# Values stored three slots sooner, fill reordered, twelve places for query spills instead of four, later first pieces, read-index product at tile 29

### What does this kernel compute?

```python
x = x + einsum('bct,bcd->bdt', x, w0[cond])                  # layer 0
q, k, v = x @ Wq.T, x @ Wk.T, x @ Wv.T                        # layer 1: per batch row b
q, k = rope(rms(q) * gain_q, pos), rope(rms(k) * gain_k, pos)  # pos = kv_len + channel
k_blocks, v_blocks = scatter(new k, new v by block_table, slot, offset)
k_all, v_all = k_blocks[block_table], v_blocks[block_table]
scores = where(pos - 128 < key position <= pos, q @ k_all * SCALE, -inf)
x = x + softmax(scores) @ v_all @ Wo.T
x = x + einsum('bct,bcd->bdt', x, w2[subj])                  # layer 2
x = x + (x @ W3.T + (x @ A[adapt].T) @ B[adapt].T * s[adapt]) # layer 3
```

### What does the change do?

Six edits, all in the order of work or in where it waits:

- The read-index product stands behind tile 29 instead of 25.
- Query tiles 2 and 3 are no longer spilled: they are copied straight to the two places `qs` from which VectorE reads. The other 28 tiles pass through twelve places instead of four: four in `end_room`, four in `xin` and four in `v_room`, the last four only once the residual spills from there have landed.
- ScalarE's first pieces of group 0 stand behind query tile 3 (the 20th copy) instead of tile 23 (the 16th). VectorE makes the first half of the penalty compare before its own first pieces, the second half in slot 1; TensorE waits for the halves apart.
- The first store of values stands inside the loop of query spills, at the 26th query, behind a wait for the gather of group 0; the load of group 0's values and the store of group 1 follow behind the spills, ahead of the residual loads.
- The refill of group 2 stands in slots 2 and 3 instead of 0 and 1, the gather that follows it in slot 4; the old blocks for group 3 are fetched in slot 0, once the first store has landed.
- In the slots, a store of values stands at the end of slot 8m+5 for group m+2, instead of slot 8m for group m+1: three slots sooner.

The diff, cut to its core:

```diff
-        spilled = [n for n in QUERIES if n >= 2]
+        spilled = [n for n in QUERIES if n >= 4]
         def q1_tile(n):
-            return q1s[n] if n < 2 else q1s[2 + spilled.index(n) % 4]
+            if n < 4:
+                return q1s[n] if n < 2 else qs[n - 2]
+            u = spilled.index(n) % SPILLS
+            return q1s[2 + u] if u < 4 else xin[u - 4][:, :] if u < 8 else x1s[u - 8]
...
         def pieces_in_slot(k, by_slot):
-            if k in (0, 1):
-                return 0, (2 * k, 2 * k + 1)
+            if k in (2, 3):
+                return 0, (2 * (k - 2), 2 * (k - 2) + 1)
...
             settled()
+            band(0)
             first_pieces(0)
...
+                if k == 1:
+                    band(1)
...
-            for i in range(2):
-                fetch_old(i, rd_idx[0:ROWS, 0, i + 2:i + 3])
+            fetch_old(0, rd_idx[0:ROWS, 0, 2:3])
...
+                if k == 0:
+                    pool.wait_ge(s_vst[0], 16)
+                    past_waits()
+                    fetch_old(1, rd_idx[0:ROWS, 0, 3:4])
+                if k == 4:
+                    pool.wait_ge(s_gnew[0], 16)
+                    gather_new(0, 2, 16)
...
             for i, n in enumerate(QUERIES):
-                if n >= 2:
+                if n >= 4:
                     sp.wait_ge(s_qc, i + 1)
-                    sp.dma_start(q_d[n, :, :], q1_tile(n)).then_inc(s_qsp[spilled.index(n) % 4], 16)
+                    sp.dma_start(q_d[n, :, :], q1_tile(n)).then_inc(s_qsp[spilled.index(n) % SPILLS], 16)
+                if i == 25:
+                    sp.wait_ge(s_gnew[0], 16)
+                    store_values(0, 0)
+            sp.wait_ge(s_vst[0], 16)
+            load_values(0, 0)
+            sp.wait_ge(s_gnew[1], 16)
+            store_values(1, 1)
...
-                    if k % 8 == 0:
-                        sp.wait_ge(s_gnew[i], 16 * fills + 16)
...
+                if k % 8 == 5 and k > 0 and k // 8 + 2 < NG:
+                    grp = k // 8 + 2
+                    sp.wait_ge(s_gnew[grp % 2], 16 * (it + grp // 2) + 16)
+                    past_waits()
+                    store_values(grp % 2, 2 * it + grp)
...
-                if n >= 2 and spilled.index(n) >= 4:
-                    act.wait_ge(s_qsp[spilled.index(n) % 4], 16 * (spilled.index(n) // 4))
+                if n >= 4 and spilled.index(n) >= SPILLS:
+                    act.wait_ge(s_qsp[spilled.index(n) % SPILLS], 16 * (spilled.index(n) // SPILLS))
+                if n >= 4 and 8 <= spilled.index(n) < SPILLS:
+                    act.wait_ge(s_spill[spilled.index(n) - 8], 16 * (NT // 4))
...
-                if n == 23:
+                if n == 3:
                     first_pieces(0)
...
-                if n == 25:
+                if n == 29:
                     pe.wait_ge(s_wtc, 5)
                     pe.wait_ge(s_dset, mark["reads"])
```

More of the change, by code:

```diff
@@ L244, in cond_resid_kernel @@
         s_scat_mid, s_scat_end = sem("tokens_out_8_to_23"), sem("tokens_out_24_to_31")
-        s_qsp = [sem(f"q_out{i}") for i in range(4)]
+        s_qsp = [sem(f"q_out{i}") for i in range(SPILLS)]
         s_gold = [sem(f"old_in{i}") for i in range(2)]
@@ L761, in _, with band @@
                     reads_out()
+            def band(half):
+                tiles = slice(NT // 2 * half, NT // 2 * half + NT // 2)
+                dve.wait_ge(s_pen1, NT // 2 * half + NT // 2)
+                v.tensor_scalar(pens[:, tiles, :], pens[:, tiles, :], (WINDOW / 2.0) ** 2, None, ALU.is_gt).then_inc(s_pen, 1)
             rope_step(None, NT // 2 - 1)
@@ L771, in _ @@
             first_pieces(1)
-            for half in range(2):
-                tiles = slice(NT // 2 * half, NT // 2 * half + NT // 2)
-                dve.wait_ge(s_pen1, NT // 2 * half + NT // 2)
-                v.tensor_scalar(pens[:, tiles, :], pens[:, tiles, :], (WINDOW / 2.0) ** 2, None, ALU.is_gt).then_inc(s_pen, 1)
             def copy_keys(it, k):
@@ L821, in slot @@
                 for n in rope_tiles(k, 0):
-                    dve.wait_ge(s_q[n % 2], 16 * (2 * it + n // 2))
+                    if k < 4:
+                        dve.wait_ge(s_qc, QUERIES.index(n) + 1)
+                    else:
+                        dve.wait_ge(s_q[n % 2], 16 * (2 * it + n // 2) - 16)
                     rotate_queries(it, n, (0,))
@@ L1041, in _, with store_values, load_values @@
                     sp.dma_start(w2_d, wpick[1][:, :]).then_inc(s_pickw[1], 16)
+            def store_values(i, g):
+                sp.dma_start(v_d[g, :, :].rearrange("(r o) c -> r o c", o=BLOCK), new[i][0:ROWS, :, 1, :]).then_inc(s_vst[i], 16)
+            def load_values(i, g):
+                by_key = v_d[g, :, :].rearrange("(f w o c) d -> o w f (c d)", f=GB, w=W, c=2)
+                for o in range(HB):
+                    sp.dma_start(vg[i][W * o:W * o + W, :, :, :].rearrange("p f c d -> p f (c d)"), by_key[o]).then_inc(s_vin[i], 16)
             for u in range(2):
@@ L1045, in _ @@
             for i, n in enumerate(QUERIES):
[L1046 removed]
+                if n >= 4:
                     sp.wait_ge(s_qc, i + 1)
[L1048 removed]
+                    sp.dma_start(q_d[n, :, :], q1_tile(n)).then_inc(s_qsp[spilled.index(n) % SPILLS], 16)
[6 more added lines that the diff above has]
+            store_values(1, 1)
+            for u in range(SPILLS):
+                sp.wait_ge(s_qsp[u], 16 * len(spilled[u::SPILLS]))
             for u in range(4):
[L1050 removed]
                 sp.wait_ge(s_spill[u], 16 * (NT // 4))
[L1052 to L1053 removed]
             for u in range(4):
```

28 lines of the change are left out of this document (11 added, 17 removed).

### What did one profiled run look like?

How to read it: one execution, slowest core, us unless ns; L and a number is a source line. 1 busy time by engine, 2 the same in 40 slices (tenths; PEclk the granted TensorE clock), 3 DMA queues, 4 the chain that set the end, 5 groups by cost and what they waited for, 6 DMA issues and landing times.

```text
span 531.7 us, 15926 instructions
## 1 busy us (share of the span) xinstructions
PE 416.2 (78%) x5302; PEld 338.6 (64%) x5302; DVE 339.5 (64%) x1156; ACT 319.5 (60%) x1018; POOL 160.2 (30%) x180
## 2 busy tenths in 40 slices
PE   2566897967753439985997987999799899899996
PEld 1355786855531327774776776777677777677774
DVE  7865699624136127782787776777588788787541
ACT  3357674648431526754776686676676777766761
POOL 5200555460041302531323333243233333312000
PEclk9998998889775557997999999999899999999999
DMA  7998775394375746775686786867768769657400
GB/s 191 387 299 312 204 242 183 130 239 119 118 158 134 144 116 149 150 207 104 166 176 144 193 182 175 178 135 184 158 161 217 155 162 241 154 159 147 72 22 22
DMA packets 87755, 90.25 MB, mean 170 GB/s; under 512 B 22459, under 2 KB 83675, under 8 KB 84992
## 3 DMA queue, kind: packets, MB, share of 16 engines
q1 hardware_dynamic: 69744, 49.57, 38.5%
q0 software_dynamic: 9600, 32.21, 23.2%
q10 hardware_dynamic: 8376, 8.03, 4.6%
HBM read 79.20 MB, written 35.39 MB: 216 GB/s over the span
## 4 chain that ended last, share of the span: by engine, by line
DMA 33%; PE 31%; DVE 11%; SPq 8%; issue 8%; ACT 7%; ACTq 1%; DVEq 0%
DMA values_by_group<-new 23%; PE bank L1460 6%; DMA q_spill<-end_room 5%; SPq L1078 3%; PE bank L1496 3%; PE bank L1449 3%; PE score_banks L1399 3%; PE bank L1430 3%; DMA xin<-in_x_dram 3%; PE bank L1364 2%; DMA blocks_room<-q_spill 2%; PE score_banks L1478 2%; PE score_banks L1350 2%; ACT pT_room L1251 2%; PE bank L1450 1%
## 5 line engine op out<-in xcount | busy, mean ns | idle before, releaser
L1242 ACT ACTIVATE p_room<-score_banks,nmax 128x176 f32<-128x176 f32 x256 | 100.9, 400 | 69.8 <-DVE nmax L791 56.2
L917 POOL TENSOR_TENSOR rms<-rms,halfpow 128x8 f32<-128x8 f32 x30 | 54.7, 1824 | 188.1 <-DVE rms L598 188.0
L1460 PE MATMUL bank<-ident,p_room 128*88 128x128 f32 x512 | 84.2, 288 | 27.5 <-ACT pT_room L1251 20.4
L1251 ACT ACTIVATE pT_room<-bank 88x512 f32<-88x512 f32 x128 | 75.5, 590 | 18.1 <-PE bank L1460 17.2
L791 DVE TENSOR_REDUCE nmax<-score_banks 128x2 f32<-128x352 f32 x128 | 61.0, 518 | 38.8 <-PE score_banks L1478 38.4
L1460 PEld LDWEIGHTS bank<-ident,p_room 128*88 128x88 f32 x512 | 53.3, 127 | 45.1 <-issue 23.3
L1279 ACT ACTIVATE new<-old 88x512 f32<-88x512 f32 x56 | 34.8, 626 | 34.0 <-DMA values_by_group<-new 33.7
L1242 ACT ACTIVATION_READ_ACCUMULATOR p_room<-score_banks,nmax 128x1 f32 x256 | 50.8, 198 | 0.0
L1496 PE MATMUL bank<-pT_room,blocks_room 88*32 88x64 f32 x1024 | 23.9, 234 | 25.3 <-ACT norm L1261 22.7
L1496 PEld LDWEIGHTS bank<-pT_room,blocks_room 88*32 88x32 f32 x1024 | 18.0, 117 | 35.1 <-ACT pT_room L1251 24.1
L783 DVE COPY blocks_room<-bank 128x352 f32<-128x352 f32 x64 | 33.0, 515 | 10.7 <-PE bank L1425 10.5
(11 more groups left out here) (247 smaller groups left out, 923.0 us busy)
## 6 DMA issues: line engine op xcount, KB each, us to landing
values_by_group<-new SPq DMA_DIRECT2D x16, 704.0 KB
blocks_room<-values_by_group SPq DMA_DIRECT2D x64, 88.0 KB
v_room<-values_by_group SPq DMA_DIRECT2D x64, 88.0 KB
xin<-in_x_dram SPq DMA_DIRECT2D x32, 128.0 KB
x_spill<-v_room SPq DMA_DIRECT2D x32, 128.0 KB
written_blocks<-new ACTq DMA_DIRECT2D x2, 2048.0 KB, 6.9
xin<-x_spill SPq DMA_DIRECT2D x32, 128.0 KB
out_dram<-end_room SPq DMA_DIRECT2D x32, 128.0 KB
```

What stands on the lines that cost most here:

```text
L917: pool.tensor_tensor(out=rms[:, i, 2, :], in0=rms[:, i, 1, :], in1=halfpow[:, :], op=ALU.pow).then_inc(s_rstd, 1)
L1242: last = a.activation(pex[:, k // 2 % 2, g, :], ps_u[half][:, i, 0:KEYS], ACT.Exp, bias=nmax[:, k // 2 % 2, g:g + 1], accum_out=rsum[:, k ...
L1251: a.activation(pT[:, 2 * half:2 * half + 2, :, :].rearrange("p g c r -> p (g c r)"), ps_t[0:HK, :], ACT.Copy).then_inc(s_ptc, 1)
L1460: last = turn_over(ps_t[0:HK, at:at + 128], pex[:, (k // 2 - 1) % 2, 2 * half + i, HK * c:HK * c + HK], ident[:, :])
```

### How fast was the old version?

| | |
|---|---|
| time, median of 3 runs | 533.43 us (529.5 to 533.53) |
| profiled execution | 534.09 us, its span 531.7 us |
| TensorE busy | 416.2 us (78%) |
| VectorE, ScalarE, GpSimd busy | 339.5, 319.5, 160.2 us |
| moved by DMA | 90.25 MB, mean 170 GB/s |
| mean granted TensorE clock | 0.92 |

### What did the forecast say?

The prediction took ScalarE's refills waiting 33.7 us for the store of values, mainly before step 8, as what a change can shorten; later, TensorE's work nearly bounds. Gains of 29 + 9 + 9 = 47 us from 534.09 gave 487 us, range 470 to 505.

### Did it help?

New time over old: 0.911, so faster.

The changed kernel takes 489.90 us (median of 4 runs, 482.49 to 495.24), the kernel before 532.79 us on the same chip (529.5 to 533.53). The ratio is 0.911 with a 95% interval of 0.901 to 0.921; a second measurement of it gave 490.92 us and 0.919 (0.914 to 0.925). So the change is worth about 42 us by the medians and 8 to 9%, 43 to 47 us, by the ratios; the prediction was 487 us, 470 to 505.

What follows compares the result with a forecast made beforehand.

Steps and rivals of the forecast that it cites:

- First query copy: End of key projection: product at tile 29 saves VectorE's 5.8 us idle time; copy moves from 104.19 to 98.4 us.
- End of the queries: Query stage: twelve places remove spill waits of 7.2 and 2.3 us; end at 136 us, bounds 135 and 142.
- Gathers and store 0: Start: gather of group 0 near 121 us, of group 1 about 134; first store of values at about 132.
- Store of group 1: Start: issued about 147 us, lands at 155 to 165; refill waits 0 to 5 us, 5 taken.
- Steps 8 to 24: After the start: the 6.62 us refill wait goes with the store three slots sooner; 9 us taken of 9.5.
- The loop: Later score steps: the remaining 5.3 us of store waits go, worth 11.7 us; 9 taken, from 0 to 12.
- The price of 2.2 us for a us of wait: Loop: a 1.91 us wait made a step 8.93 us instead of 4.76, so a wait costs 2.2 times itself.
- the bound of 1.1 us on what could still be seen: Loop: with seven slots of slack, only a 17.8 us landing could still cause a wait, by 1.1 us at most.
- Queries 2 and 3 not spilled: Query stage: two spills and two loads go away, part of the queries ending at 136 us.
- Half the gain taken back by transfers: Rival, 27%: queue limits the start, store of group 1 costs 8.29 us, loop gives 4 of 9; 503 us.
- The refill waiting for old blocks: Loop rival: earlier store slows old blocks; 5% slower, 559 us at 2.5 us a refill; 6% partial, 507 to 528.
- Neither of the others: Rivals: fuller gain, 476 us or a little below (10%); store still in slot 8m, waits move to gather, 530 us (2%).

Runs made afterwards that it cites:

- the two edits of that order: Kernel before with the stores of groups 0 and 1 right behind the last query spill and the loop's store in slot 8m+5: 502.82 us, ratio 0.951.
- four places: Changed kernel with four spill places for queries again instead of twelve: 493.97 us (before 531.39), ratio 0.930.
- the kernel before with only its first two stores moved: Kernel before with the stores of groups 0 and 1 right behind the last query spill, ahead of waits and loads: 511.38 us (before 532.81).
- first store behind spills: Changed kernel with the first store of values behind all query spills instead of at the 26th query: 490.92 us (before 529.57).
- refill in slots 0 and 1: Changed kernel with the refill of group 2 back in slots 0 and 1: 490.95 us (before 531.39).
- store 1 first: Changed kernel with SyncE's store of group 1's values ahead of the load of group 0's values: 493.18 us (before 529.57).
- store 1 on ScalarE's queue: Changed kernel with the store of group 1's values issued by ScalarE in slot 1 instead of by SyncE: 486.03 us (before 529.57), ratio 0.920.
- gather held: Changed kernel with GpSimd's gather of new blocks for group 2 held until the store of group 1's values has landed: 488.36 us (before 529.57).
- two kernels built on the one before: Kernel before with the first two stores right behind the last query spill: 511.38 us; the same with the loop's store in slot 8m+5 too: 502.82 us.
- the late store: Changed kernel with the loop's store of values back in slot 8m: 505.10 us (before 531.39), ratio 0.954.
- SyncE's order alone: Kernel before with its first two stores behind the last query spill and the loop's store in slot 8m+5: 502.82 us (before 528.15), ratio 0.951.

### Why was the prediction right, step by step?

The cause that it named holds: SyncE's order made the waits for the store, and the two edits of that order are 25 of the 42 us. The sizes hold less well. Of the 47 us forecast the profiled execution shows 38.2: 23.1 of 29 up to step 8, 5.0 of 9 from there to step 24, 10.1 of 9 behind. That the median lies 3 us from the forecast is in part luck, since the execution in which the terms can be read took 495.24 us.

- **First query copy.** 98.4 forecast, 99.41 found; the undone edit says about 4 us where I took all 5.8 us of VectorE's idle time.
- **End of the queries.** 136 forecast; the last copy is at 134.96 us. The size holds, its use does not: I added every us gained ahead of step 0 to step 8, and with four places step 0 came 15.4 us later and step 8 no later. That step of the sum failed. It does not fail for every delay: with the product at tile 25 all comes 4 us later, the store of group 1 too, which again takes about 21 us (155.33 to 176.07), and step 8 is late by as much. And the 2.3 us of "issue" that I took off are still there (2.32 us): they stand right behind four transfers that ScalarE issues itself (from 101.87 us), not behind a spill.
- **Penalty compare: nothing.** Mis-sized by 2 us: in the kernel before TensorE waited 2.02 us for it ahead of slot 0, and now doesn't. Step 0 came at 141.02 us, 2.2 earlier than 143.2.
- **Gathers and store 0.** Gather 0 at 125.09 instead of 121, gather 1 at 133.56 (134), store 0 at 135.27 (132). Why gather 0 came late the trace doesn't say ("issue"); undoing the store's place in the query loop costs 2.5 us at step 8.
- **Store of group 1.** The term that was mis-sized. I took 155 to 165 us for its landing, from durations of 7.7 to 17.8 us, and 5 us of wait; it took 21.4 us, the wait was 10.95 us, TensorE's behind it 10.71 us, and step 8 came at 180.93, not 175. In these runs the long landings go with GpSimd's old blocks for group 3 being issued ahead of it:

| kernel | old blocks' issue minus the store's, us | store landed in, us |
|---|---|---|
| changed | -2.4 | 21.4 |
| first store behind spills | -2.2 | 21.4 |
| refill in slots 0 and 1 | -2.4 | 21.5 |
| store 1 first | +2.4 | within 13.6 |
| store 1 on ScalarE's queue | +4.5 | within 10.0 |
| gather held | +4.5 | within 8.5 |
| four places | +4.8 | within 9.3 |

  The three other profiled executions of this start, with the old blocks 2.2 to 2.7 us ahead, have landings of 20.7 to 21.5 us. But the order alone does not make a landing long. Store 0 of the changed kernel has the old blocks of group 2 0.3 us ahead of it and landed within 12.7 us, and ten stores of its loop have old blocks 4 to 7 us ahead and landed within 12 to 19 us. The sum of the gathers is a rival that fits as well: beside each long landing GpSimd issued three more gathers, 3.4 to 8.4 us behind the store; beside the short ones these came only once the store had landed, or, with store 1 first, 8.9 us behind it. No edit moved the old blocks alone, so the cause of the 21.4 us stays open between the two.

  Either way it is the meeting of a store and gathers that I had set against the change, in the wrong place: I weighed it in the loop, where seven slots of slack nearly cover it (the longest landing in the changed kernel's loop, 277.72 to 296.66 us, made a wait of 2.39 us), and not in the start, where the store went at 151.17 us and ScalarE wanted its buffer at 161.60, 10.4 us later. The Trainium skill has a rule for it in "DMA: Bandwidth & Descriptors", section "Queues, rings and completion order": an engine takes turns between its queues, a packet at a time. Long landings beside gathers of another queue fit that; their size, about twice the short ones, is from these runs alone.
- **Refill of group 2 in slots 2 and 3.** No wait, as forecast. Alone the edit is worth 3.5 us at step 8 in the trace, and nothing that the times tell.
- **Steps 8 to 24: 9 us forecast, 5.0 found.** The wait of 6.62 us did go, but a standstill of TensorE came in its place (below), so that step 22 still takes 9.31 us, not 14.22. Nor was the loop's store needed for these 5 us: with it back in slot 8m the steps took 41.8 us, and in the kernel before with only its first two stores moved 42.9 us, with waits of 2.04 and 0.69 us where the 6.62 us stood. Why that store took 18.2 us in the kernel before, the runs do not say.
- **The loop: 9 forecast, 10.1 found.** The undone edit gives 10 to 13 us in the trace and 15 us in the medians. The price of 2.2 us for a us of wait was too high: it compares with a mean step of 4.76 us, but the step at that place takes 5.2 to 5.8 us in other groups without a wait, which makes 1.6 to 2.0. And the bound of 1.1 us on what could still be seen was too low, as the landing of 18.9 us shows.
- **Queries 2 and 3 not spilled.** I priced only the transfers saved. The two kernels built on the one before show more: without this edit their loads, behind the stores, make a wait of 7.5 to 8 us on VectorE, which takes the place of the one removed.
- **The rivals.** Half the gain taken back by transfers: its mechanism was at work, in the store of group 1, for the 6 us by which step 8 missed its forecast, and not for 16. The refill waiting for old blocks: only 2.33 us with four places and 1.40 us with the gather held. Neither of the others was seen.

### What carries over to other kernels?

Before a stage is shortened, ask which transfer ends it and what that transfer will then meet: here time won ahead of a store was lost in its landing beside the gathers. A store that others wait for belongs ahead of waits and loads that nobody waits for (21 us of 533 here), and loads moved behind it need a reader that can wait, or no load at all (the 7.51 us of VectorE). Undoing edits one at a time shows what each is worth in its company; building the main one alone on the old kernel shows what the others were there for.

### What did the runs show of the hardware?

TensorE stops in the middle of a row of 32 equal products in step 22, with no semaphore to wait for. The changed kernel, timeline of TensorE:

```profile
214.95 0.55 PE L1527 MATMUL bank<-pT_room,blocks_room 88*32 88x64 f32 x25 [0.30 <-ACT norm L1290]
217.56 0.32 PE L1527 MATMUL bank<-pT_room,blocks_room 88*32 88x64 f32 x7 [2.06 <-issue]
```

The windows around it, same columns as above:

```profile
214.09:217.50 3.41, 1.11 (x42) 0.71 (x42) 1.49 (x5) 1.60 (x6) 0.00 (x0) 1.00 1.07 197
217.50:220.00 2.50, 2.44 (x15) 2.02 (x15) 1.75 (x6) 1.03 (x4) 0.22 (x1) 0.57 0.91 171
220.00:223.40 3.40, 3.40 (x19) 2.52 (x17) 1.85 (x6) 2.70 (x7) 1.76 (x2) 0.81 0.76 202
```

And the DMA queues from 214 to 215 us (packets, MB, share of 16 engines):

```profile
q8 instruction: 1, 0.02, 7.3%
```

The break falls after the same 25 products in the changed kernel's second execution and in all its variants but the one with the late store, 0.86 to 2.57 us long, and in the kernel with SyncE's order alone (2.89 us). In eight of these traces a transfer of instructions ran 2 to 4 us ahead of its end. Step 22 is the last of the first pass through the loop of slots 8 to 23; in the changed kernel's later passes the products of that line run without such a break. Where TensorE waits just ahead of that place for something else, as in the kernel before (7.03 us), with the late store (2.45 us) and with the first two stores of before moved (1.10 us), there is no break. That the products behind it wait for their instructions fits all this, but no run tests it, and another such transfer, at 223 us of the changed kernel, has no break behind it. The standstill also shows the price of a short wait: 2.06 us of idleness, then the granted clock at 0.57 (1.2 GHz is 0.50) and 0.81 until step 24, 9.3 us for a step that takes 5.2 to 5.8 at the same place of later groups without a wait. So this wait cost 1.7 to 2.0 times itself; the prediction had 2.2. The wait of 2.39 us in the loop, with a step of 9.4 us instead of 5.7, cost about 1.5 times itself.
